# A two-layer attention kernel: earlier preparation steps, and the first group's rows loaded in two chunks

**Profile.** How to read it: one execution, slowest core, us unless ns; L and a number is a source line. 1 busy time by engine, 2 the same in 40 slices (tenths; PEclk the granted TensorE clock), 3 DMA queues, 4 the chain that set the end, 5 groups by cost and what they waited for, 6 DMA issues and landing times.

```text
span 599.5 us, 11218 instructions
## 1 busy us (share of the span) xinstructions
PE 518.8 (87%) x3562; PEld 212.9 (36%) x3610; DVE 474.3 (79%) x1601; ACT 395.0 (66%) x909; POOL 242.2 (40%) x425
## 2 busy tenths in 40 slices
PE   3437899999999989999699889999699899999985
PEld 2213333333334443333234443433233344333334
DVE  6969989889897988789498887788498887989215
ACT  1301687686867688687377688678476777686861
POOL 8136962222121462895113164597303152222134
PEclk9759999999999999999799999999899999999996
DMA  6351221101010100322220200312311110200001
GB/s 205 106 168 35 65 85 47 51 2 52 4 49 3 50 1 21 87 61 80 65 81 2 80 2 15 102 38 82 107 42 41 41 58 20 80 4 1 2 1 37
DMA packets 17547, 31.06 MB, mean 52 GB/s; under 512 B 2224, under 2 KB 13008, under 8 KB 15504
## 3 DMA queue, kind: packets, MB, share of 16 engines
q1 hardware_dynamic: 16512, 29.07, 16.4%
q10 hardware_dynamic: 976, 1.27, 0.7%
HBM read 19.45 MB, written 7.34 MB: 45 GB/s over the span
## 4 chain that ended last, share of the span: by engine, by line
PE 54%; DVE 16%; ACT 10%; POOL 7%; issue 6%; DMA 4%; SPq 3%; ACTq 0%; DVEq 0%; POOLq 0%
PE bank L1087 17%; PE six_banks L1134 15%; PE six_banks L1142 13%; DVE top_lo L946 7%; ACT probs L719 6%; PE bank L1008 2%; DMA qg<-top_partsT 2%; PE bank L1002 2%; PE bank L1049 2%; POOL rot L344 2%; DMA scratch_q<-qk_parts 1%; DMA kg<-scratch_k 1%; DVE masked L941 1%; POOL rot L354 1%; ACT top_partsT L686 1%
## 5 line engine op out<-in xcount | busy, mean ns | idle before, releaser
L719 ACT ACTIVATE probs<-six_banks 128x512 f32<-128x512 f32 (+2 forms) x720 | 308.0, 489 | 130.0 <-PE six_banks L1134 109.3
L1142 PE MATMUL six_banks<-kg,qg 125*128 125x512 bf16 (+3 forms) x768 | 245.6, 334 | 41.2 <-DMA kg<-scratch_k 18.1
L1134 PE MATMUL six_banks<-qg,kg 128*128 128x512 bf16 (+3 forms) x720 | 222.7, 328 | 5.6 <-ACT probs L719 1.9
L946 DVE TENSOR_REDUCE top_lo<-six_banks 128x1 f32<-128x512 f32 x256 | 160.7, 683 | 42.9 <-PE six_banks L1142 41.7
L591 POOL TENSOR_SCALAR_AFFINE_SELECT probs<-probs 128x512 f32<-128x512 f32 x128 | 81.4, 636 | 250.3 <-ACT probs L719 233.6
L1087 PE MATMUL bank<-probs,vg 128*32 128x512 f32 (+3 forms) x1536 | 165.5, 497 | 0.8 <-issue 0.8
L1134 PEld LDWEIGHTS six_banks<-qg,kg 128*128 128x128 bf16 x768 | 73.0, 98 | 196.7 <-ACT probs L719 125.9
L941 DVE CUSTOM_DVE_ANT_0 masked<-six_banks,causal,top_lo 128x512 bf16<-128x512 f32 (+3 forms) x256 | 126.7, 546 | 15.1 <-PE six_banks L1142 13.9
L941 DVE CUSTOM_DVE_ANT_0 masked<-six_banks,causal 128x512 bf16<-128x512 f32 (+3 forms) x256 | 110.9, 487 | 30.4 <-PE six_banks L1142 30.4
L1142 PEld LDWEIGHTS six_banks<-kg,qg 125*128 125x128 bf16 x768 | 75.5, 99 | 81.0 <-issue 22.2
L1087 PEld LDWEIGHTS bank<-probs,vg 128*32 128x32 f32 x1536 | 32.1, 108 | 42.0 <-issue 31.4
(11 more groups left out here) (102 smaller groups left out, 384.8 us busy)
## 6 DMA issues: line engine op xcount, KB each, us to landing
qg<-scratch_q SPq DMA_DIRECT2D x48, 192.0 KB
kg<-scratch_k SPq DMA_DIRECT2D x24, 192.0 KB
scratch_k<-qk_parts SPq DMA_DIRECT2D x8, 384.0 KB, 2.6
scratch_q<-qk_parts SPq DMA_DIRECT2D x8, 384.0 KB, 2.6
rot<-rot SPq DMA_DIRECT2D x24, 128.0 KB, 2.3
turn<-in_tables SPq DMA_DIRECT2D x2, 1024.0 KB, 9.7
qg<-top_partsT SPq DMA_DIRECT2D x128, 3.0 KB
x_sb<-in_x SPq DMA_DIRECT2D x4, 256.0 KB, 7.1
```

Of the source, the lines that this page charges most:

```text
L719: nc.scalar.activation(probs[u % P_RING][:, j, 0:width(t)], bank[score_bank(e)[0]][:, 0:width(t)], ACT.Exp, scale=SCALE).then_inc(exp_done, 1)
L946: nc.vector.tensor_reduce(dst[:, T, j:j + 1], bank[MAX_BANK + m % M_RING][:, 0:w], AX.X, ALU.max).then_inc(max_done, 1)
L1134: nc.tensor.matmul(bank[sbank][:, 0:w], kg[k][:, jk, P * kt:P * (kt + 1)], qg[k][:, j, q0:q0 + w], start=True, stop=True).then_inc(scores, 1)
L1142: nc.tensor.matmul(bank[MAX_BANK + m % M_RING][:, 0:mw], qg[k1][0:MAX_ROW, j, P * T:P * (T + 1)], kg[k1][0:MAX_ROW, jk, key:key + mw], sta ...
```

**Starting point.**

- median of 3 runs: 603.97 us (602.8 to 605.67)
- the profiled execution: 601.25 us, its span 599.5 us
- TensorE busy (PE): 518.8 us, 87%
- VectorE busy (DVE): 474.3 us, 79%
- ScalarE busy (ACT): 395.0 us, 66%
- GpSimd busy (POOL): 242.2 us, 40%

**Computes.**

```python
x = x + attn_a(layernorm(x))          # q, k, v, rotary turn, softmax(causal(q k^T / sqrt(8))) v, Wo
x = x + ffn(layernorm(x))             # x @ int4(kernel) + bias + (x @ a) @ b
x = x + attn_b(layernorm(x))          # 16 key heads, another rotary order
x = x + ffn(layernorm(x))
```

**Patch.** Chunks 0 and 1 are turned and split one after the other instead of interleaved, and each chunk's q goes to a scratch of its own (scratch_first), from which the first group's rows are loaded in two halves. Slot -1 begins with the two steps of maxima that need only chunk 0 (keys and queries below 512); the other ten follow once the second half has landed, so the max rows of group 0's second chunk come two steps later in the slot, and VectorE instead of GpSimd splits them. The normalising of chunks 2 and 3 moves from VectorE to ScalarE, with GpSimd making the shifts. VectorE's other preparations go between the first steps. The side work of preparation is put at other steps, and its roundings, rests and spills follow their projections by fewer steps: the spill by 9 instead of 11.

```diff
+FIRST_LATE = 2
+FIRST_MAX_STEPS = MAX_STEPS[KT:KT + FIRST_LATE] + MAX_STEPS[:KT] + MAX_STEPS[KT + FIRST_LATE:]
+def max_step(G, t):
+    return (FIRST_MAX_STEPS if G == 0 else MAX_STEPS)[t]
+def max_row_step(G, t):
+    return t - FIRST_LATE if G == 0 else t
...
+def shifted(site, i):
+    return normed(site, i) - (PER_BATCH if site == 0 else 0)
...
-place_side(-1, None, 0, 2, (), (0, 2, 4, 6))
+place_side(-1, None, 0, 2, (), (2, 3, 4, 6))
 place_side(-1, None, 0, 3, (), (5, 7, 9, 11))
 for _b in range(BATCH):
     _first, _second = PER_BATCH * _b + 1, PER_BATCH * _b
-    place_side(GPB * (_b + 1), 0, 1, _first, (0, 2, 6, 7), (12, 14, 16, 17))
-    place_side(GPB * (_b + 1), 0, 1, _second, (4, 5, 9, 11), (18, 19, 21, 23))
+    place_side(GPB * (_b + 1), 0, 1, _first, (0, 2, 6, 7), (12, 14, 16, 21))
+    place_side(GPB * (_b + 1), 0, 1, _second, (4, 5, 9, 11), (17, 18, 19, 23))
...
-        HEAD_BANK = {"q": (0, 1), "k": (2, 3), "q_swapped": (4, 5), "k_swapped": (6, 7), "v": (2, 3), "ln_T": (6, 7)}
+        HEAD_BANK = {"q": (0, 1), "k": (2, 3), "q_swapped": (4, 5), "k_swapped": (6, 7), "v": (4, 5), "ln_T": (6, 7)}
...
+        scratch_first = nc.dram_tensor("scratch_first", (PER_BATCH, PARTS, HEAD, HEADS, CHUNK), BF16, kind="Internal").ap()
...
+        def loads(G):
+            return sum(LOADS + (PARTS if 0 < g < GPB else 0) for g in range(G % BUFS, G + 1, BUFS))
+        def q_rows(G, rows, j, at, n):
+            if G >= GPB:
+                return qg[G % BUFS][rows, j, at:at + n]
+            first = CHUNK * (J * (at // CHUNK) + j) + at % CHUNK
+            return qg[G % BUFS][rows, :, :].rearrange("p j n -> p (j n)")[:, first:first + n]
...
-                if rows == "q":
+                if rows == "q" and G < GPB:
+                    for i in range(PER_BATCH):
+                        load_chunk(queue, G, i, at, group_in[k])
+                elif rows == "q":
                     queue.dma_start(qg[k][at:at + HEAD * PARTS, :, :].rearrange("p h n -> p (h n)"),
...
+        def load_chunk(queue, G, i, at, done):
+            queue.dma_start(qg[G % BUFS][at:at + HEAD * PARTS, :, :].rearrange("p h n -> p (h n)")[:, J * CHUNK * i:J * CHUNK * (i + 1)],
+                            scratch_first[i, :, :, J * G:J * G + J, :].rearrange("a d h n -> d a (h n)")).then_inc(done, 16)
+        def load_first_rows(queue, i, rows):
+            queue.wait_ge(spilled, 16 * 2 * (i + 1))
+            if rows == "q":
+                queue.wait_ge(q_filled, 1)
+            else:
+                queue.wait_ge(k_filled, 1)
+            done, columns = (first_half_in, group_in[0])[i], slice(CHUNK * i, CHUNK * (i + 1))
+            for r in range(PARTS):
+                at = r * HEAD * PARTS
+                if rows == "q":
+                    load_chunk(queue, 0, i, at, done)
+                else:
+                    of = scratch[0][1][0, r, :, 0, columns]
+                    queue.dma_start(kg[0][at:at + HEAD * PARTS, 0, columns],
+                                    of.unsqueeze(1).to_broadcast([HEAD, PARTS, CHUNK])).then_inc(done, 16)
+        def split_max(eng, ns, G, c):
+            t = top[G % BUFS][:, CT * c:CT * c + CT, :]
+            steps = 3 * (halves(G, c) - 1)
+            eng.wait_ge(max_done, PER * (G + 1) if c == 0 else PER * G + (KT + (FIRST_LATE if G == 0 else 0)) * J)
+            if steps > 0:
+                eng.wait_ge(parts_done, halves(G, c) - 1)
+            ns.tensor_copy(top_parts[c][:, :, :, 0], t).then_inc(top_step, 1)
+            eng.wait_ge(top_step, steps + 1)
+            ns.tensor_tensor(rest[:, c, :, :], t, top_parts[c][:, :, :, 0], ALU.subtract).then_inc(top_step, 1)
+            eng.wait_ge(top_step, steps + 2)
+            ns.tensor_copy(top_parts[c][:, :, :, 1], rest[:, c, :, :]).then_inc(top_step, 1)
+            eng.wait_ge(top_step, steps + 3)
+            ns.tensor_tensor(top_parts[c][:, :, :, 2], rest[:, c, :, :], top_parts[c][:, :, :, 1],
+                             ALU.subtract).then_inc(parts_done, 1)
...
-                sp.dma_start(scratch[l][s][b, :, :, :, CHUNK * c:CHUNK * (c + 1)].rearrange("a d h n -> (d h) a n"),
+                to = scratch_first[c] if l == b == s == 0 else scratch[l][s][b, :, :, :, CHUNK * c:CHUNK * (c + 1)]
+                sp.dma_start(to.rearrange("a d h n -> (d h) a n"),
...
-            for G in range(2):
-                load(G, ("q",))
+                load_first_rows(sp, i, "q")
+            load(1, ("q",))
             sp.dma_start(turn[:, 1, :, :], tables[1]).then_inc(turn_in[1], 16)
...
-                    for ago, action in ((2, swap), (11, spill)):
+                    for ago, action in ((2, swap), (9, spill)):
...
-                    if t == 9 and N + 1 < GROUPS:
+                    if max_row_step(N + 1, t) == 9 and N + 1 < GROUPS:
...
                 inv_std(0, i)
+                mean_shift(0, i)
             pool.wait_ge(rstd_done[0], CHUNKS)
+            pool.wait_ge(shift_done[0], CHUNKS - PER_BATCH)
             fill_k(2)
...
-                for ago, action in ((4, times_table), (5, sum_of_turn), (8, rest_of_part0), (10, rest_of_part1)):
+                for ago, action in ((4, times_table), (5, sum_of_turn), (7, rest_of_part0), (9, rest_of_part1)):
...
-                        split_max(N, 0)
-                    if t == 8 and N + 1 < GROUPS:
-                        split_max(N + 1, 1)
+                        split_max(pool, nc.gpsimd, N, 0)
+                    if t == 8 and 0 < N + 1 < GROUPS:
+                        split_max(pool, nc.gpsimd, N + 1, 1)
...
-                for ago, action in ((7, round_part0), (9, round_part1)):
+                for ago, action in ((6, round_part0), (8, round_part1)):
...
-            first, second = ((0, 0, 1), (0, 0, 0)), ((0, 1, 1), (0, 1, 0))
-            for chunk in first:
-                round_part0(*chunk)
-            round_part1(*first[0])
-            round_part0(*second[0])
-            round_part1(*first[1])
-            round_part0(*second[1])
-            for chunk in second:
-                round_part1(*chunk)
-            for G in range(2):
-                load_rows(act, G, "k")
+            for i in range(PER_BATCH):
+                round_part0(0, i, 1)
+                if i == 1:
+                    load_first_rows(act, 0, "k")
+                round_part0(0, i, 0)
+                round_part1(0, i, 1)
+                round_part1(0, i, 0)
+            load_first_rows(act, 1, "k")
+            load_rows(act, 1, "k")
+            for i in range(PER_BATCH, CHUNKS):
+                for t in range(CT):
+                    normalise(0, i, t)
             for N in range(-1, GROUPS):
                 for t in range(NSTEP):
                     u = N * NSTEP + t
                     if not 0 <= N < GROUPS:
                         for j in range(J):
-                            if N < 0 and t == PARTS_AT[0] + 1 and j == 0:
+                            if N < 0 and max_row_step(N + 1, t) == PARTS_AT[0] + 1 and j == 0:
...
-            turn_products(0, 1)
-            turn_products(0, 0)
-            rest_of_part0(dve, nc.vector, 0, 0, 1)
-            turn_products(1, 1)
-            rest_of_part1(dve, nc.vector, 0, 0, 1)
-            rest_of_part0(dve, nc.vector, 0, 0, 0)
-            turn_products(1, 0)
-            rest_of_part1(dve, nc.vector, 0, 0, 0)
-            rest_of_part0(dve, nc.vector, 0, 1, 1)
-            rest_of_part0(dve, nc.vector, 0, 1, 0)
-            rest_of_part1(dve, nc.vector, 0, 1, 1)
-            rest_of_part1(dve, nc.vector, 0, 1, 0)
+            for i in range(PER_BATCH):
+                for s in (1, 0):
+                    turn_products(i, s)
+                for s in (1, 0):
+                    rest_of_part0(dve, nc.vector, 0, i, s)
+                for s in (1, 0):
+                    rest_of_part1(dve, nc.vector, 0, i, s)
             for i in range(PER_BATCH, CHUNKS):
                 dve.wait_ge(x_in[i], 16)
                 stats(0, i)
-            dve.wait_ge(small_in, 32)
-            for i in range(PER_BATCH):
-                for t in range(CT):
-                    bias_v(0, i, t, HEAD_BANK["v"][i])
-            for i in range(PER_BATCH, CHUNKS):
-                normalise(0, i)
-            dve.wait_ge(ffn_in, 48)
-            nc.vector.tensor_reduce(qs[:, 0:1], quant[:, :], AX.X, ALU.max, apply_absolute_value=True) \
-                .then_inc(absmax_done, 1)
-            dve.wait_ge(v_zeros, BUFS)
-            for k in range(BUFS):
-                nc.vector.memset(vg[k][:, :, :, V_AT + HEAD:V_AT + HEAD + 1], 1.0).then_inc(v_ones, 1)
             dve.wait_ge(consts_ready, 2)
+            def before_first(t):
+                if t < PER_BATCH:
+                    for tile in range(CT):
+                        bias_v(0, t, tile, HEAD_BANK["v"][t])
+                elif t == 2:
+                    dve.wait_ge(ffn_in, 48)
```

(39 more changed lines are left out.)

**Outcome.** Run time stayed within half a per cent, down by 0.26%.

| | before | after |
|---|---|---|
| median of 20 runs | 603.33 us (601.79 to 605.69) | 601.58 us (600.16 to 605.37) |
| the profiled execution, its span | 601.25 us, 599.5 us | 600.9 us, 599.0 us |

The ratio after to before is 0.9974, with a 95% interval from 0.9962 to 0.9986: faster by 0.26%, 1.6 us, where 4 us had been forecast. The time lies within the range given.

What follows compares the result with a forecast made beforehand. What the change touches was taken as bounded by TensorE's 18.1 us start wait for k rows and 11.8 us of max-row waits at groups 6/7 and 10/11. Start +3, boundaries -7, sum -4: 600 us, range 593 to 606.5.

Steps and rivals of the forecast that it cites:

- The start: Before the first score: GpSimd's later rotations and ScalarE's roundings ahead of the maxima copy delay it; +3 us charged.
- The boundaries: Groups 6/7 and 10/11: last q projected and spilled sooner, max-row waits vanish; 3 to 4 us each, 7 credited.
- GpSimd's denser work just before gives back about 3 us each: Just before boundaries 6/7 and 10/11: denser GpSimd work gives back about 3 us of each boundary's gain.
- the low clock after the idle time: Behind the waits at groups 6/7 and 10/11: some matmuls at low clock should vanish too; no separate size.
- the earlier maxima don't reach the scores: At the start: half load brings first maxima some 10 us forward, but this isn't expected to reach the scores.
- 2.5 us later: GpSimd before rotating chunks 2 and 3: two added mean shifts and ScalarE's row issues delay it about 2.5 us.
- first score near 71 us: At the start: first score, at 66.88 us before, comes near 71, behind table products, sums and two ScalarE roundings.
- The 1.1 us that were to come back: After the start: later GpSimd stalls shrink, so only 3 us of the first score's 4.1 us delay are charged.

**Why the prediction had the sign right and the size wrong.**

The prediction was a loss of 3 us at the start and a gain of 7 us at two later boundaries between groups, 4 us faster in all. Measured: 1.6 us faster (ratio 0.9974, interval 0.9962 to 0.9986). The main cause is that the new start costs time, and nearly eats up what the new steps of layer 1's preparation gain: with those steps alone on the old kernel the time fell by 6.4 us (ratio 0.9894, interval 0.986 to 0.9928), with the new start alone it rose by 4.4 us (1.0073, interval 1.005 to 1.0097). The start costs time because ScalarE's copy of the first maxima stands behind roundings that wait for GpSimd, and GpSimd begins its rotations 4.6 us later. Both intervals are some us wide and hold the forecast terms, 7 and 3 us, if the latter just at the edge; which term missed is read from the traces.

**The boundaries: right, the size a little high.** The step said that the last q, projected and spilled sooner, takes away waits of up to 5.8 us for the next group's max rows behind it on the same queue, that GpSimd's denser work just before gives back about 3 us each, and that 7 us remain. The wait of 5.85 us at groups 6/7 is gone, the stretch before it took 3.6 us more, and 3.6 us remained there and 2.2 us at groups 10/11, 5.8 us together; the steps alone measured 6.4 us (4.8 us in the spans of the profiled executions). TensorE's matmuls behind the old wait took 0.63 us, at a granted clock of 0.50 from 293.3 to 296 us; those after the change took 0.38 us at 1.00, so the cost of the low clock after the idle time went with it, as forecast.

**The start: right in mechanism, too small in size. This is the term that failed.** The step said that the earlier maxima don't reach the scores, that GpSimd begins its rotations of the next chunks 2.5 us later, and that ScalarE copies the first maxima only behind two roundings that wait for GpSimd's sums: first score near 71 us, 4.1 us later than before, of which 3 us were charged. The order is in the trace as described, but the first score came at 73.48 us, 6.6 us later than before, and the start alone cost 4.4 us (5.4 us in the spans of the profiled executions). Part by part:

- GpSimd began its rotations at 59.77 instead of 55.20 us, 4.6 us later and not 2.5; that is 2.1 of the 2.5 us by which the first score missed the forecast. Its first statistics came 3.0 us later (31.32 instead of 28.29 us), because VectorE came later to it behind the second chunk: for 1.6 us of this it stood for a rounding that ScalarE could not do while it was issuing row loads. The two mean shifts and what hangs on them took another 1.4 us. With GpSimd's reduction, which has some 15 us of idle time around it, moved ahead into a stretch where GpSimd stands idle, the rotations began at 48.34 us, the first score came at 68.94 us, and the time was 598.01 us (ratio 0.9915, interval 0.9867 to 0.9963): GpSimd's lateness does hold the start.
- VectorE's split of the maxima was not counted at all. It took 5.0 us, from 59.70 to 64.73 us; GpSimd had needed 1.1 us. In the changed kernel it was hidden, as the first of the roundings began only at 66.00 us, so it is no part of the 6.6 us there. It came to light with the roundings of one chunk put behind the copy: then the copy stood right behind the split, and the first score came at 70.11 us, still 3.2 us later than before.
- The 1.1 us that were to come back, from shorter stalls on GpSimd later, did come back in size: with the start alone the first score was 6.5 us later than before and the span 5.4 us longer. Of this 0.7 us came at the boundary of groups 6/7, where the wait for max rows was 5.06 instead of 5.85 us; that shorter stalls on GpSimd gave it is not shown. So it is the delay of the first score that was mis-sized, and not what comes back of it.

**What the earlier half load did.** In the changed kernel the first maxima product did come 9.5 us sooner (29.80 instead of 39.26 us). But it starts two steps that need only the first chunk, and the first scores wait for the maxima of the second chunk. Those could start when the second half had landed, at 38.61 us, and ended at 59.67 us, before the change at 59.46. So the earlier half moved nothing that the first score waits for, and with GpSimd's reduction out of the way the first score (68.94 us) was still 2.1 us later than before the change. The prediction was right that the earlier maxima don't reach the scores, but had given GpSimd and the order behind it as the only reason. No run has the half load by itself.

**What to carry to other kernels.**

A transfer cut in halves gains only if the work that the second half lets go is not what the next stage waits for: follow the last half, not the first. When side work gets shorter distances, look at each in-order queue for a short step on the main path (here a 0.57 us copy) that has slid behind an operation waiting for a slow engine. And when a small task changes its engine, look at what its new engine shares with the one that is busy at that moment.

**What the runs showed of the hardware.**

VectorE's four operations of the split, 128x16 each, took 1.36, 1.18, 1.19 and 1.19 us while GpSimd multiplied from SBUF to SBUF in pieces of some 1.23 us (4.91 us for four). In the run with GpSimd's reduction moved ahead GpSimd was done when the last two began, and they took 0.18 and 0.19 us; the first two took 0.60 and 1.11 us, each ending within 0.1 us of a GpSimd operation (the second at 60.45 + 1.11 = 61.56 us, GpSimd's at 60.37 + 1.15 = 61.52 us). VectorE's maxima, which read PSUM, went on at their usual time beside the same GpSimd work: one of 128x384 took 0.60 us at 51.86 us, while GpSimd multiplied, and 0.60 us in the changed kernel at 52.92 us, while it stood. The Trainium skill's page "SBUF — State Buffer", in its section "SBUF: two separate sides", says that the two engines share a pair of ports under an exclusive lock that is held for a whole instruction; the traces agree, with the 0.18 us that became 1.19 for the same operation.

GpSimd's reduction over partitions is 0.38 us in the rows, but 7.96 us of idle time stood ahead of it and 7.03 us behind it in the kernel before, and 8.07 and 7.15 us after the change; it takes GpSimd out for some 15 us. In the run with the reduction moved ahead 5.94 us stood ahead of it. The Trainium skill's page "GPSIMD Engine Reference", in its section "Instruction dispatch", puts about 6 us on the first call of a freshly loaded kernel; the 5.94 us are of that size and the 7.96 and 8.07 us are longer, but that it is this load which fills them no run here shows.

TensorE's clock in the stretch of the changed kernel around the first score, with its neighbours (us from the start, length, busy time of TensorE, its weight loads, VectorE, ScalarE and GpSimd, granted clock, share of the DMA engines and GB/s):

```profile
66.00:73.00 7.00, 3.05 (x16) 2.45 (x18) 1.51 (x14) 2.92 (x5) 6.77 (x10) 0.50 0.18 42
73.00:77.00 4.00, 3.94 (x10) 1.43 (x10) 2.77 (x4) 3.09 (x6) 4.00 (x4) 0.50 0.22 77
77.00:80.00 3.00, 3.00 (x17) 1.13 (x15) 2.86 (x5) 2.86 (x7) 3.00 (x4) 0.97 0.19 64
```

The granted clock was 0.50 (1.2 GHz of 2.4) from 66 to 77 us, after TensorE had stood 5.1 us for VectorE, up to 65.12 us; it was busy for 3.05 of the 7 us up to 73. The first nine products from 73.06 us on took 0.63 us each instead of 0.38. In the kernel before the clock was 1.00 from 62 to 73 us, with the first score at 66.88.
